# Expert results added by VectorE alone, attention projections on TensorE, and the start of the attention stage reordered

**Profiler page.** One profiled execution on the slowest core, in us unless ns is written; L12 is line 12 of the kernel. 1 busy time (PEld: TensorE's weight loads), 2 busy tenths in 40 slices (PEclk: granted clock), 3 DMA queues, 4 the chain that ended last, 5 costly groups with the idle time before them and its releaser, 6 DMA issues. The chain is left out here.

```text
span 620.1 us, 10341 instructions
## 1 busy us (share of the span) xinstructions
PE 490.9 (79%) x2713; PEld 355.9 (57%) x2714; DVE 441.6 (71%) x940; ACT 303.4 (49%) x587; POOL 140.5 (23%) x240
## 2 busy tenths in 40 slices
PE   2699999979367999999999998101299999999333
PEld 2456667658343666666666665001288888888222
DVE  4988888743554667566666664296788999995797
ACT  2833343417612333444444443055788888886352
POOL 1300000002327550444444444491000000000021
PEclk9899999995557999999999999555689999999756
DMA  8745449208329630222223221712011111100004
GB/s 290 321 136 178 161 144 382 86 2 247 102 63 346 212 119 26 77 85 86 87 85 92 85 85 60 250 38 85 34 69 69 68 68 68 68 34 0 0 0 135
DMA packets 37109, 70.40 MB, mean 114 GB/s; under 512 B 4347, under 2 KB 29698, under 8 KB 34274
## 3 DMA queue, kind: packets, MB, share of 16 engines
q1 hardware_dynamic: 31226, 58.59, 28.1%
q0 software_dynamic: 3792, 10.39, 4.7%
q10 hardware_dynamic: 2072, 1.20, 0.6%
HBM read 40.86 MB, written 18.83 MB: 96 GB/s over the span
## 5 line engine op out<-in xcount | busy, mean ns | idle before, releaser
L917 PE MATMUL PSUM<-ARENA,SMALL 128*128 (+1 forms) x252 | 95.0, 501 | 0.0
L821 ACT ACTIVATE SMALL<-SMALL 128x192 f32<-128x192 f32 x63 | 28.7, 456 | 106.1 <-DVE SMALL L1086 106.1
L1086 DVE TENSOR_SCALAR SMALL<-PSUM,SMALL 128x192 f32<-128x192 f32 x63 | 30.1, 477 | 66.3 <-PE PSUM L918 66.3
L939 PE MATMUL PSUM<-ARENA,SMALL 97*128 (+1 forms) x252 | 72.4, 410 | 1.4 <-ACT SMALL L804 1.4
L744 POOL DMA_INDIRECT token_y<-SMALL x47 | 46.2, 982 | 97.7 <-ACT SMALL L811 97.7
L348 PE MATMUL PSUM<-ARENA 128*128 128x512 f16 x256 | 59.9, 388 | 6.1 <-DVE ARENA L468 6.1
L1324 PE MATMUL PSUM<-XLN,ARENA 128*128 128x256 f32 x256 | 61.1, 382 | 0.0
L917 PEld LDWEIGHTS PSUM<-ARENA,SMALL 128*128 128x128 f32 x252 | 44.3, 196 | 17.8 <-issue 1.5
L939 PEld LDWEIGHTS PSUM<-ARENA,SMALL 97*128 97x128 f32 x252 | 43.4, 192 | 16.1 <-issue 12.6
L1324 PEld LDWEIGHTS PSUM<-XLN,ARENA 128*128 128x128 f32 x256 | 46.5, 192 | 5.3 <-issue 0.2
L1311 PE MATMUL PSUM<-CONST,ARENA 128*128 128x128 f32 x256 | 36.9, 280 | 12.4 <-ACT ARENA L1245 12.4
(11 more groups left out here) (259 smaller groups left out, 1094.2 us busy)
## 6 DMA issues: line engine op xcount, KB each, us to landing
ARENA<-adj SPq DMA_DIRECT2D x16, 1024.0 KB, 4.8
ARENA<-EDGES SPq DMA_DIRECT2D x16, 512.0 KB, 2.9
slot_x<-ARENA SPq DMA_DIRECT2D x6, 1032.0 KB, 13.1
ARENA<-L_ffn_expert_w SPq DMA_DIRECT2D x4, 1536.0 KB, 12.6
SMALL<-slot_x SPq DMA_DIRECT2D x47, 129.0 KB, 2.1
ARENA<-token_y SPq DMA_DIRECT2D x8, 512.0 KB, 6.8
ARENA<-L_ffn_expert_w SPq DMA_DIRECT2D x4, 768.0 KB, 14.9
X<-x SPq DMA_DIRECT2D x4, 512.0 KB, 7.6
```

What stands on the lines that cost most here:

```text
L917: nc.tensor.matmul(ps_h[s], xT[:, s, k, :], of_expert(w1, e, k), start=(k == 0), stop=False)
L939: last = nc.tensor.matmul(ps_y[s], tT[0:rows_, s, k, :], of_expert(w2, e, k, rows_), start=(k == 0), stop=(k == KI - 1))
L1086: nc.vector.tensor_scalar(gate[:, s], h[:, :, 0], c(3), c(5), ALU.min, ALU.max).then_inc(S["swi"], 1)
```

**Starting point.**

| | us |
|---|---|
| median of 3 runs | 623.5 (621.16 to 623.81) |
| the profiled execution: its span | 620.1 |
| VectorE busy | 441.6 (71%) |
| TensorE busy | 490.9 (79%) |
| ScalarE busy | 303.4 (49%) |
| GpSimd busy | 140.5 (23%) |
| 401 to 421: VectorE, GpSimd, ScalarE, TensorE busy | 19.86, 18.84, 10.24, 0.00 |
| 471 to 591: TensorE, VectorE, ScalarE busy | 107.65, 107.52, 87.42 |

**Reference program.**

```python
# mixture: two results per token, weighted, and the shared expert's
x = x + (cw[:, e1] * expert_e1(ln) + cw[:, e2] * expert_e2(ln) + shared(ln))

# attention, on ln = layernorm(x), 2048 x 256
in_fts = ln @ W1.T                      # 2048 x 128
f_1 = in_fts @ w2 + b2                  # one number per row
f_2 = in_fts @ w3 + b3                  # one number per column
logits = f_1[:, None] + f_2[None, :]
coefs = softmax(leaky_relu(adj * logits, 0.01) - 1e9 * (adj <= 0), axis=1)
x = x + relu(coefs @ ln)
```

**Patch.** The experts' results are added to `x` by VectorE, one after the other; GpSimd has no work there. The products with `u` move from VectorE, GpSimd and ScalarE to TensorE: `x` is transposed, ScalarE copies the transposed tiles out of PSUM, and TensorE multiplies them by `u` (two columns) into `ps_f`. The statistics' chain waits only for what an operation reads; `eps` and `1/D` are applied by the square root's activation, a square root on one element is done in the block before, and the bias of f2 is added when ScalarE copies f2 out of PSUM. In attention VectorE masks row 1 and makes row 0's leaky line before it makes the fp16 remainders, which are read from another buffer, and TensorE's first transposes no longer wait for the two forms of `ln`.

```diff
@@ -143,6 +143,21 @@
     mixture(nc, dram, mem, sem)
     attention(nc, dram, mem, sem)
     fp8_product(nc, mem, sem)
+
+
+class Steps:
+
+
+    def __init__(self, engine, semaphore):
+        self.engine, self.semaphore, self.count = engine, semaphore, 0
+
+    def done(self, instruction):
+        self.count += 1
+        instruction.then_inc(self.semaphore, 1)
+        return self.count
+
+    def need(self, count):
+        self.engine.wait_ge(self.semaphore, count)
 
 
...
@@ -255,6 +270,7 @@
                                     pattern=[[-1, P]], channel_multiplier=1).then_inc(const_ready, 1)
             pool.wait_ge(const_ready, 3)
             nc.gpsimd.tensor_copy(identity16, identity).then_inc(const_ready, 1)
+            nc.gpsimd.memset(mem["eps"], EPS).then_inc(const_ready, 1)
             pool.wait_ge(slope_ready, 1)
             for t in range(NT // 2):
                 nc.gpsimd.tensor_scalar(scaled[:, t], x[:, t], col(slope, t), col(offset, t), ALU.mult, ALU.add
...
@@ -555,10 +571,10 @@
     after = Region(mem["ARENA"], mem["ARENA"].shape[1])
     SOME = 4
     y_in = [after.take(F32, TOPK, SOME, D) for _ in range(NT // SOME)]
-    product = [after.take(F32, NT, D) for _ in range(2)]
     att_w1, att_w23 = after.take(F32, D), after.take(F32, 2)
-    u_wide = after.take(F32, 2, D)
-    f_raw, u_sum, f_bias = mem["f_raw"], mem["u_sum"], mem["f_bias"]
+    u_cols = after.take(F32, KD, 2)
+    new_xT = after.take(F32, 2, 2 * KD, P)
+    u_sum, f_bias = mem["u_sum"], mem["f_bias"]
 
     const = mem["const"]
     before = const.take(BF16, P)
...
@@ -582,6 +598,9 @@
     ps_count = bank[6][0:NE, 0:1]
     ps_base, ps_start = bank[7][:, 0:E], bank[7][0:NB, 32:34]
     ps_tile = bank[6][0:1, 64:64 + NS]
+    ps_new_x = [bank[1 + s].rearrange("p (b q) -> p b q", q=P) for s in range(2)]
+    ps_u = bank[0]
+    ps_f = mem["ps_f"] = bank[5][:, 0:NT * 2].rearrange("p (t c) -> p t c", c=2)
     ps_params = bank[4][:, 0:7 * (NS + 1)].rearrange("p (c s) -> p c s", s=NS + 1)
 
...
@@ -745,20 +764,6 @@
                     out=token_y, out_offset=bass.IndirectOffsetOnAxis(ap=y_row[:, m % 4], axis=0),
                     in_=y_out[:, m % 4], in_offset=None).then_inc(y_stored[m % 4], 16)
 
-            def both_results(c):
-                pool.wait_ge(y_landed[c], 16 * TOPK)
-                nc.gpsimd.tensor_tensor(y_in[c][:, 0], y_in[c][:, 0], y_in[c][:, 1], ALU.add).then_inc(S["combined_half"], 1)
-
-            pool.wait_ge(S["u_ready"], 1)
-            both_results(0)
-            for c in range(NT // SOME):
-                if c + 1 < NT // SOME:
-                    both_results(c + 1)
-                pool.wait_ge(S["combined"], c + 1)
-                some = slice(c * SOME, (c + 1) * SOME)
-                nc.gpsimd.tensor_tensor(product[0][:, some], x[:, some], u_wide[:, 0].unsqueeze(1).to_broadcast([P, SOME, D]),
-                                        ALU.mult).then_inc(S["product_ready"], 1)
-
         consts = mem["b_consts"]
 
         @block.scalar
...
@@ -838,17 +843,21 @@
             for c, name in enumerate(("L1_gnn_b2", "L1_gnn_b3")):
                 act.dma_start(f_bias[:, c:c + 1], dram[name].rearrange("(p o) -> p o", o=1).to_broadcast([P, 1]),
                               allow_slow_non_contiguous=True).then_inc(S["att_w_in"], 16)
+            nc.scalar.activation(soft[0:1, 0, 0:1], ones[0:1, 0:1], ACT.Sqrt)
             act.wait_ge(S["u_summed"], 1)
-            nc.scalar.activation(u_wide.rearrange("p c d -> p (c d)"), bank[0], ACT.Copy).then_inc(S["u_ready"], 1)
-
-            for c in range(NT // SOME):
-                for which, made in ((1, "product2_ready"), (0, "product_ready")):
-                    if which and c == NT // SOME - 1:
-                        continue
-                    act.wait_ge(S[made], c + 1)
-                    for t in range(c * SOME, (c + 1) * SOME):
-                        nc.scalar.activation(product[which][:, t], product[which][:, t], ACT.Identity,
-                                             accum_out=f_raw[:, which, t:t + 1]).then_inc(S["f_raw_ready"], 1)
+            nc.scalar.activation(u_cols.rearrange("p k c -> p (k c)"), ps_u[:, 0:2 * KD], ACT.Copy).then_inc(S["u_ready"], 1)
+
+            def new_xT_out(pair, s):
+                act.wait_ge(S["new_x_turned"], pair + 1)
+                if pair >= 2:
+                    act.wait_ge(S["f_summed"], pair - 1)
+                nc.scalar.activation(new_xT[:, s], ps_new_x[s], ACT.Copy).then_inc(S["new_xT_ready"], 1)
+
+            for pair in range(NT // 2):
+                new_xT_out(pair, pair % 2)
+            act.wait_ge(S["u_summed"], 2)
+            nc.scalar.activation(u_sum, ps_u[:, 8:10], ACT.Copy).then_inc(S["u_ready"], 1)
+            act.wait_ge(S["u_ready"], 2)
 
         @block.tensor
         def _(pe):
...
@@ -969,10 +978,37 @@
                 turn_t(n, n % 2)
                 contract(n, n % 4, expert(n, False), False)
             pe.wait_ge(S["att_w_in"], 16 * 5)
-            for c in range(2):
-                last = nc.tensor.matmul(bank[0][:, c * D:(c + 1) * D], att_w23[:, c:c + 1].to_broadcast([P, P]), att_w1,
-                                        start=True, stop=True)
+            for k in range(KD):
+                last = nc.tensor.matmul(ps_u[:, 2 * k:2 * k + 2], att_w1[:, k * P:(k + 1) * P], att_w23, start=True, stop=True)
             last.then_inc(S["u_summed"], 1)
+            pe.wait_ge(S["u_ready"], 1)
+            for k in range(KD):
+                last = nc.tensor.matmul(ps_u[:, 8:10], ones, u_cols[:, k], start=(k == 0), stop=(k == KD - 1))
+            last.then_inc(S["u_summed"], 1)
+
+            def turn_new_x(pair, s):
+                pe.wait_ge(S["combined"], pair // 2 + 1)
+                if pair >= 2:
+                    pe.wait_ge(S["new_xT_ready"], pair - 1)
+                for i in range(2):
+                    for k in range(KD):
+                        last = nc.tensor.transpose(ps_new_x[s][:, i * KD + k, :], x[:, pair * 2 + i, k * P:(k + 1) * P], identity)
+                last.then_inc(S["new_x_turned"], 1)
+
+            def f_of(pair, s):
+                pe.wait_ge(S["new_xT_ready"], pair + 1)
+                for i in range(2):
+                    for k in range(KD):
+                        last = nc.tensor.matmul(ps_f[:, pair * 2 + i, :], new_xT[:, s, i * KD + k, :], u_cols[:, k],
+                                                start=(k == 0), stop=(k == KD - 1))
+                last.then_inc(S["f_summed"], 1)
+
+            turn_new_x(0, 0)
+            for pair in range(1, NT // 2):
+                turn_new_x(pair, pair % 2)
+                f_of(pair - 1, (pair - 1) % 2)
+            f_of(NT // 2 - 1, (NT // 2 - 1) % 2)
+            pe.wait_ge(S["f_summed"], NT // 2)
 
         @block.vector
         def _(dve):
...
@@ -1101,23 +1137,15 @@
             dve.wait_ge(S["z_added"], NT + 2)
 
             for c in range(NT // SOME):
-                tiles = range(c * SOME, (c + 1) * SOME)
                 some = slice(c * SOME, (c + 1) * SOME)
-                dve.wait_ge(S["combined_half"], c + 1)
-                nc.vector.tensor_tensor(x[:, some], x[:, some], y_in[c][:, 0], ALU.add).then_inc(S["combined"], 1)
+                dve.wait_ge(y_landed[c], 16 * TOPK)
+                nc.vector.tensor_tensor(x[:, some], x[:, some], y_in[c][:, 0], ALU.add).then_inc(S["half_combined"], 1)
+                dve.wait_ge(S["half_combined"], c + 1)
+                nc.vector.tensor_tensor(x[:, some], x[:, some], y_in[c][:, 1], ALU.add).then_inc(S["combined"], 1)
                 dve.wait_ge(S["combined"], c + 1)
-
-                for t in tiles:
+                for t in range(c * SOME, (c + 1) * SOME):
                     nc.vector.bn_stats(stats[:, t], x[:, t]).then_inc(S["stats_done"], 1)
-                if c == 0:
-                    dve.wait_ge(S["u_ready"], 1)
-                    link(nc.vector.tensor_reduce(u_sum, u_wide, AX, ALU.add))
-                nc.vector.tensor_tensor(product[1][:, some], x[:, some], u_wide[:, 1].unsqueeze(1).to_broadcast([P, SOME, D]),
-                                        ALU.mult).then_inc(S["product2_ready"], 1)
-            dve.wait_ge(S["product2_ready"], NT // SOME)
-            nc.vector.tensor_reduce(f_raw[:, 1, some], product[1][:, some], AX, ALU.add).then_inc(S["f_raw_ready"], 1)
             dve.wait_ge(S["stats_done"], NT)
-            dve.wait_ge(S["f_raw_ready"], 2 * NT - SOME + 1)
 
 
 def run_tiles(engine, step):
...
@@ -1183,12 +1211,11 @@
     pT = arena.take(F32, PLAIN, CHUNK * P)
     pT_high, pT_low = (arena.take(FP16, CHUNKS - PLAIN, CHUNK * P) for _ in range(2))
     f2 = arena.take(F32, N)
-    split = l_row[:, 1].rearrange("p (t d) -> p t d", d=D)
+    split = p_row[:, 1].rearrange("p (t d) -> p t d", d=D)
     small = Region(mem["SMALL"], SMALL_WORDS)
-    f_raw, u_sum, f_bias = mem["f_raw"], mem["u_sum"], mem["f_bias"]
```

(81 more changed lines are left out.)

**Estimate beforehand.** The prediction took one chain, not an engine's average, to bound the kernel where the change acts: VectorE's adds, then TensorE's remaining products. Savings of 7.8 + 1.1 + 1 = 9.9 us gave 613.5 us, range 610 to 617.

**After the run.** New time over old: 0.9828, so faster.

| | before | after |
|---|---|---|
| median of 4 runs, us | 623.03 (621.16 to 623.81) | 612.36 (609.93 to 613.49) |
| ratio | | 0.9828, 95% interval 0.9807 to 0.985 |
| span of the profiled execution | 620.1 | 608.2 |
| VectorE, GpSimd busy, us | 441.6, 140.5 | 430.8, 117.3 |
| TensorE, ScalarE busy, us | 490.9, 303.4 | 511.4, 295.3 |

What follows compares the result with a forecast made beforehand.

Steps and rivals of the forecast that it cites:

- the work inside the experts' block: Experts' block, after the results arrive: ends at about 416 instead of 423.8, saving 7.8 us.
- VectorE's additions drop from 3.02 to about 1.2 us without GpSimd: Experts' block: with GpSimd silent, a 1024-column add costs VectorE 1.23 us, against 3.02 beside GpSimd.
- The prediction's way to a slower kernel: Experts' block: adds stay at 3.02 us without GpSimd, stage closes 6 us later, about 628 us; slower given 0.02.
- The price of 1.23 us: Experts' block: cost of one 1024-column VectorE add, read from a row where GpSimd hardly overlapped it.
- TensorE needs some 4 us behind the last addition: End of the experts' block: 20 small products left, some 4 us with the copies between, ending about 416.
- 20 small operations: TensorE's products left after the fourth group's second add, 0.2 us each, from 6.37 us for 32.
- VectorE's own part: Experts' block: two adds and statistics per group of four tiles, 3.9 us; fourth group's second add ends near 411.4.
- the boundary stays at 4.6 us: Stage boundary, up to the first statistics operation: 4.6 us, left unchanged by the change.
- the statistics' chain gives 1.1 us: First statistics operation to wide f2 products, 3.1 us before: fewer waits and earlier square root table save 1.1 us.
- the order of the first rows gives 1 us: First attention rows: TensorE starts its turns about 2.3 us earlier, VectorE's work is only reordered; counted as 1 us.

**Why the prediction was right, and where its terms were not.**

The forecast was 613.5 us and the kernel took 612.36 (medians 623.03 to 612.36, 10.7 us less). The sum was right while two of its terms were wrong by about 4 us each, in opposite directions: the work inside the experts' block gave 3.8 us and not 7.8, and the gap behind it gave 3.9 where nothing was expected. That the two cancelled was luck.

**The main cause.** GpSimd left the stretch in which the experts' results are added to `x`. It cost twice there, each time shown by a run: it shut VectorE out while it worked (additions of 3.02 us beside it took 1.22 without it), and it held up the start of the next block long after it had worked (by 6.9 us behind its last operation). Together with the projections that moved to TensorE this gave 7.7 of the 10.7 us (3.8 inside the block, 3.9 at its end), by the two profiled executions; the statistics' chain gave 1.3, the order of the first attention rows 2.1, and the rest of the kernel took 0.4 longer. What the absence of GpSimd gives inside the block if the projections stay where they were was not run.

**That VectorE's additions drop from 3.02 to about 1.2 us without GpSimd: right.** The prediction's way to a slower kernel, additions of 3.02 us without GpSimd, would have needed another cause for them. The kernel before shows how the two engines took turns (GpSimd's L759 is a product with u, L750 an addition of two results; VectorE's L1107 adds to `x`, L1111 takes statistics):

```profile
399.68 3.21 POOL L750 TENSOR_TENSOR ARENA<-ARENA 128x1024 f32<-128x1024 f32 x1 [0.32 <-DMA ARENA<-token_y]
...
409.08 2.98 POOL L759 TENSOR_TENSOR ARENA<-X,ARENA 128x1024 f32<-128x1024 f32 x1
410.12 3.02 DVE L1107 TENSOR_TENSOR X<-X,ARENA 128x1024 f32<-128x1024 f32 x1
...
412.02 3.33 POOL L750 TENSOR_TENSOR ARENA<-ARENA 128x1024 f32<-128x1024 f32 x1
...
413.17 1.41 DVE L1111 BATCH_NORM_STATS2 CONST<-X 128x6 f32<-128x256 f32 x4
...
419.44 2.00 POOL L759 TENSOR_TENSOR ARENA<-X,ARENA 128x1024 f32<-128x1024 f32 x1 [1.16 <-DVE X L1107]
```

GpSimd's product runs from 409.08 to 412.06. VectorE's addition, recorded from 410.12, ends at 413.14, 1.08 us behind the product; GpSimd's next addition, recorded from 412.02, takes 3.33 us where the first one of the stage took 2.34, so 0.99 us more, and VectorE's addition went on for 1.12 us of it. GpSimd's last product, beside the statistics and only the beginning of another VectorE operation, took 2.00. So the operations with two inputs of the two engines ran one behind the other, and a group of four tiles took 6.23 us. After the change all eight additions took 1.21 to 1.23 us and a group 3.83. With four GpSimd products put back beside the additions, their results unused, additions took 3.25 and 1.94 us until GpSimd was done, and the block ended 4.8 us later, counted from its first addition. This agrees with the Trainium skill, the page SBUF — State Buffer, the section Who interferes with whom: a VectorE instruction with two SBUF inputs contends with a GpSimd instruction that reads SBUF, and the port pair that the two engines share is an exclusive lock. The rows show both directions of it: VectorE held up from 410.12, GpSimd from 412.02.

The price of 1.23 us was right, but the prediction misread the row that it came from. It took that addition, 399.46 to 400.69, for one that GpSimd hardly overlapped; GpSimd's second addition is recorded from 399.68, so the two overlapped for 1.0 us. VectorE's had started first, and GpSimd's was the one that took longer, 3.21 us instead of 2.34.

**That TensorE needs some 4 us behind the last addition: mis-sized; it took 9.0.** Of the 7.8 us forecast inside the block only 3.8 came. The prediction counted 20 small operations and took 0.2 us for each from the row of the products that spread f2 over the partitions, 32 records in 6.37 us. In this trace a float32 product is two records: that row's 32 belong to 16 products, one for each tile of rows, and not to 32, as the account of the kernel before has it. What is left when TensorE takes up the last group, the transposes of the last two pairs (8) and the products of the last three (12), is 32 records, and they took 6.75 us. And TensorE was behind before that: a pair of tiles is 12 records and took 2.45 us at a granted clock of 0.50, VectorE delivers one each 1.9, and the backlog at the last addition was 2.25 us. The prediction had costed the tail as if TensorE had caught up with every group before. VectorE's own part came as forecast, 13.95 us from the first addition to the last one's end; the prediction's terms, eight additions and the statistics of three groups, add up to 14.1, where it went on with 14.4, and behind them it had 4.6 us rather than the 4 of its 20 operations. This margin of 0.9 us made the miss smaller than its own terms would have made it. The clock's part: with TensorE kept busy by 96 extra transposes the first group ran in a window granted 0.99 and its first four products took 1.05 us instead of 1.86, but the grant was back at 0.50 for the groups behind, and the block took as long as without (23.1 us against 22.95).

**That the boundary stays at 4.6 us: wrong; it fell to 0.67.** The prediction took the gap between the experts' block and the attention block for a fixed price and did not ask which engine was the last to arrive. It was GpSimd. The next block began 6.93 us behind the end of GpSimd's last operation before the change, 6.92 with only its last product moved to VectorE, and 7.11 where one GpSimd addition was put at the end of the block in the kernel after; the gap behind the other engines was 4.59, 0.89 and, with TensorE last and GpSimd long quiet, 0.67. In the kernel before, moving that one product to VectorE gave 2.8 us by itself (621.4 to 618.6, interval of the ratio 0.9939 to 0.9979). That the gap is tied to GpSimd's work and not to the other engines' is shown; what GpSimd does in these 7 us no record shows, and it stays open.

**That the statistics' chain gives 1.1 us: right, 1.27 to VectorE's first mask.** No run separates its parts. TensorE's products for f2 began 1.72 us behind the first statistics operation instead of 3.09. ScalarE then was the one that VectorE's first mask waited for: its copies of f2 ended at 428.28, 1.4 us behind TensorE's end, with its table load and eight scaled tiles recorded right ahead of them.

**That the order of the first rows gives 1 us: low; it gave 2.07 from VectorE's first mask to row 1's leaky line.** The prediction held VectorE's work for fixed, as it was only reordered. But the eight remainders took 3.9 us where they were made behind a short operation, and 2.8 us behind the leaky line, a long one; 1.1 of the 2.07 us come from there. The rest is waits: 0.3 us ahead of the remainders, 0.3 us for ScalarE's line of row 1, and single tenths between the others. With only the order of the rows undone the stretch was back at 13.8 us (13.72 before, 11.65 after). The 0.37 us that the rest of the kernel took longer are not shown to belong to the order: behind row 1's leaky line it took 168.11 us in the kernel after and 168.8 with the order undone, against 167.74 before. That VectorE's issue runs ahead while a long operation lasts fits the gaps of 0.23 to 0.25 us that vanish, but is argued from them, not shown.

**What does not belong to the change.** In the profiled executions the results were there 1.2 us earlier after the change. The kernel before with only GpSimd's last product moved, whose code is that of the kernel before up to there, had them at 395.84, as early as the changed kernel (395.82), and kernels whose code is that of the changed one up to there had them at 395.1 to 397.6. So this part of the spans' 11.9 us is left out. That the rest, 10.7, is to a tenth what the medians show is in part chance, as the profiled run after is the fastest of four, 2.4 us under their median.

**What to carry to other kernels.**

At a meeting of all engines ask which one arrives last, and count GpSimd's arrival from well behind its last recorded operation: here 7 us, so its work has to end that much ahead of the others or go elsewhere. Where GpSimd and VectorE both have two inputs in SBUF, as in these rows, their operations are no parallel work; cost the two in a row, and moving the work to VectorE may win even where VectorE looks full. Work moved to an idle TensorE is costed by records at the clock it is granted there, and against the pace of the engine that feeds it, not by the last piece alone.

**What the runs showed that was not expected.**

- The next block began 6.92 to 7.11 us behind GpSimd's last arithmetic operation, in three kernels, with nothing of GpSimd's recorded in between, and in one of them nothing of any engine's or of the DMA's; with GpSimd quiet for over 14 us it began 0.67 us behind the last operation of the others.
- TensorE stayed at a granted clock of 0.50 from 404 to 416 though its records fill every microsecond there. With 96 transposes of a constant ahead it was granted 1.00 before the results came and 0.99 in the window with the first group, and 0.50 in the next one, in which it waited 1.6 us for the second group, and from there on.
- A loop of eight VectorE operations took 3.9 us behind a short operation and 2.8 us behind one of 2.35 us.
